# ScalarE alone casts the cell counts in all fourteen groups of a graph kernel's first dense pass

**Trace summary.** How to read it: one execution, slowest core, us unless ns; L and a number is a source line. 1 busy time by engine, 2 the same in 40 slices (tenths; PEclk the granted TensorE clock), 3 DMA queues, 4 the chain that set the end, 5 groups by cost and what they waited for, 6 DMA issues and landing times. The chain is left out here.

```text
span 10821.5 us, 232397 instructions
## 1 busy us (share of the span) xinstructions
PE 8015.4 (74%) x80215; PEld 7381.0 (68%) x80215; DVE 5254.4 (49%) x10728; ACT 3869.4 (36%) x3451; POOL 6148.5 (57%) x5186
## 2 busy tenths in 40 slices
PE   2566766660499999999992553343689999999999
PEld 1455555550388888888882552343689999999999
DVE  5555555532244444444444200000377777777777
ACT  0000000000011111111110574464556777777777
POOL 5577777756688888888887677777520010010100
PEclk7677677765666666666665786776899999999999
DMA  5444444534555555555552232232557778878788
GB/s 110 104 137 137 136 136 138 138 78 27 58 56 56 57 56 56 56 56 57 56 56 50 90 102 79 65 96 81 172 190 231 236 243 277 274 260 267 261 269 255
DMA packets 1492105, 1423.20 MB, mean 132 GB/s; under 512 B 1266139, under 2 KB 1278933, under 8 KB 1490933
## 3 DMA queue, kind: packets, MB, share of 16 engines
q1 hardware_dynamic: 1143858, 1273.82, 41.0%
q0 software_dynamic: 344496, 138.92, 12.7%
q10 hardware_dynamic: 3218, 2.40, 0.1%
HBM read 1129.10 MB, written 285.46 MB: 131 GB/s over the span
## 5 line engine op out<-in xcount | busy, mean ns | idle before, releaser
L1507 PE MATMUL ds_sums<-xp,ds_cnt 128*128 128x144 bf16 x54880 | 3586.0, 230 | 1052.0 <-ACT ds_cnt L1445 919.8
L1507 PEld LDWEIGHTS ds_sums<-xp,ds_cnt 128*128 128x128 bf16 x54880 | 3546.4, 100 | 1089.6 <-issue 1021.3
L2025 POOL DMA_INDIRECT scat<-e_sums,e_sidx x1568 | 2434.3, 1552 | 516.5 <-issue 374.2
L1421 ACT CAST ds_cnt<-ds_raw 128x3072 bf16<-128x3072 uint8 x784 | 2157.4, 2752 | 703.6 <-PE ds_sums L1507 700.5
L1741 DVE CAST ds_cnt<-ds_raw 128x4096 bf16<-128x4096 uint8 x784 | 1801.0, 2297 | 639.4 <-PE ds_sums L1507 582.7
L713 POOL DMA_INDIRECT p_rows<-tab_in,src_i x1568 | 1497.9, 955 | 573.9 <-issue 475.4
L1879 POOL DMA_INDIRECT adj<-cell_n,cell_at x1312 | 1301.6, 992 | 400.1 <-issue 400.1
L1445 ACT CAST ds_cnt<-ds_raw 128x7168 bf16<-128x7168 uint8 (+1 forms) x196 | 1051.0, 5430 | 756.4 <-DMA ds_raw<-adj 722.3
L2178 DVE TENSOR_SCALAR e_later<-e_sums,first_max,spare_id 128x4 f32<-128x4 f32 x392 | 115.7, 295 | 1452.5 <-DMA scat<-e_sums,e_sidx 1452.5
L2063 ACT COPY e_sums<-e_p_m 128x208 f32<-128x208 f32 x392 | 130.2, 332 | 1832.5 <-DMA scat<-e_sums,e_sidx 1278.9
L1577 DVE TENSOR_REDUCE ds_ring<-ds_sums 128x144 f32<-128x432 f32 x180 | 94.4, 553 | 1387.1 <-PE ds_sums L1507 1383.1
(11 more groups left out here) (388 smaller groups left out, 9751.1 us busy)
## 6 DMA issues: line engine op xcount, KB each, us to landing
ds_raw<-adj SPq DMA_DIRECT2D x980, 896.0 KB
adj<-OUT SPq DMA_DIRECT2D x392, 448.0 KB
e_wrow<-tab_rank SPq DMA_DIRECT2D x1568, 40.5 KB
e_attr<-in_edge_attr_dram SPq DMA_DIRECT2D x195, 160.0 KB
p_rows<-tab_in,src_i POOLq DMA_INDIRECT x1568
emb_edge<-p_rows SPq DMA_DIRECT2D x392, 64.0 KB, 1.8
adj<-cell_n,cell_at POOLq DMA_INDIRECT x1568
e_es<-emb_edge SPq DMA_DIRECT2D x196, 128.0 KB
```

Source lines behind the costliest of these rows:

```text
L1421: nc.scalar.copy(cnt[:, n % 2, TD:TB, :], raw[:, n % ABUF, TD:TB, :]).then_inc(s_ca, 1)
L1507: ins = nc.tensor.matmul(sums[:, j, (k - 3 * j) * XW:(k - 3 * j + 1) * XW], cnt[:, n % 2, b, k * P:(k + 1) * P], xp[:, t * TB + b, :], sta ...
L2025: nc.gpsimd.indirect_dma_start(out=L["scat"][j][:, :], out_offset=bass.IndirectOffsetOnAxis(ap=sidx[:, s, j:j + 1], axis=0), in_=sums[:, s ...
```

**Starting point.**

| what | value |
|---|---|
| time, median of 3 runs | 10832.01 us (10829.35 to 10833.35) |
| profiled execution, its own time | 10823.11 us |
| its span | 10821.5 us |
| TensorE matmul busy | 8015.4 us, 74% |
| VectorE busy | 5254.4 us, 49% |
| ScalarE busy | 3869.4 us, 36% |
| GpSimd busy | 6148.5 us, 57% |
| ScalarE casts of the first pass (L1445) | 196, the first at 6080.6 us, the last at 7839.1 us |
| VectorE casts of the first pass (L1812) | 42, the first at 7656.2 us, the last at 7839.1 us |

**Task.**

```python
def _graph_conv(x, src, dst, w_rel, w_root, b, num_nodes):
    agg = jax.ops.segment_sum(x[src], dst, num_segments=num_nodes)
    return agg @ w_rel + x @ w_root + b
src, dst = (edge_index[0], edge_index[1])
n = x.shape[0]
h = jax.nn.relu(_graph_conv(x, src, dst, w_rel1, w_root1, b1, n))
out = _graph_conv(h, src, dst, w_rel2, w_root2, b2, n)
...
x = _layernorm(x + _L2_gnn_ref(x, edge_index, L2_gnn_w_rel1, ...), axis=-1)
x = _layernorm(x + _L3_gnn_ref(x, edge_index, L3_gnn_weight, L3_gnn_bias), axis=-1)
```

**Modification.**

`AG` is 14, the number of groups. With `ACT_ONLY` at 14 instead of 11, ScalarE's cast covers the whole tile (`at` is 0) in all fourteen groups of the first pass. VectorE makes no cast there: it adds `14 * NT` to the semaphore `s_cd` at the start instead of `11 * NT`, TensorE waits for ScalarE's semaphore alone, and so do the loads of this pass. Passes 1 to 4 are as before.

```diff
--- before.py
+++ after.py
@@ -989,7 +989,7 @@
                 pool.wait_ge(s_put[s], 16 * RB * RSTEPS)
 
 
-ACT_ONLY = AG - 3
+ACT_ONLY = AG
 E0_PARTS, E0_READ, E0_STEPS = 4, 6, 7
 
 
```

**Forecast.** ScalarE's casts in the first pass's last three groups were taken to bound the path to the end: 69.3 us later plus 1 us for TensorE's last tile, so 10832 + 70 = 10902 us, range 10889 to 10914.

**Effect.** New time over old: 1.0089, so slower.

The changed kernel takes 10926.33 us (median of 4 runs, 10922.44 to 10933.36) where the kernel before takes 10832.68 us beside it: a ratio of 1.0089, 95% interval 1.0076 to 1.0101. That is 94 us slower, where 70 were forecast, and above the forecast's range. The profiled execution took 10922.44 us, its span 10920.8 us, against 10823.11 and 10821.5 us before.

What follows compares the result with a forecast made beforehand.

Steps and rivals of the forecast that it cites:

- ScalarE alone would set the pace: First pass, last three groups: TensorE waits for ScalarE, 42 casts x 6.07 = 255 us back to back from 7656.19.
- the way to end not slower: First pass: ScalarE keeps up, GpSimd sets the last group's start; 36 us paid against 42 won, 10826 us; within 0.2% 0.04.
- the earlier wait for the last scatter would be hidden: First pass, last group: its cells have landed by 7826, when ScalarE is free, so it follows without a gap.
- the forecast's term: End of the first pass: the last cast ends near 7911.1 instead of 7841.83, 69.3 us later.
- the last scatters would go out earlier: First pass, GpSimd: without VectorE's casts slowing scatters, the last cells land some 42 us earlier, near 7744.
- worth nothing: First pass: the last cells landing some 42 us earlier gains nothing while ScalarE is busy until 7826.
- The last tile of TensorE, 1 us: End of the first pass: 1 us added for TensorE's last tile at a lower granted clock.

**Why the direction was right and the size wrong.**

The main cause of the loss is ScalarE's pace. It casts a whole tile in 6.07 us, where the two engines together kept up with TensorE at 3.50 us per tile, and the last three groups of the first pass, 42 tiles, run back to back on the path to the next pass. In the measured kernels this loss, 106 us by the traces, was lessened by 37 us, as a wait of the kernel before was now hidden, and raised again by 36 us, as padding writes slowed the loads, which the forecast did not have. Measured by itself, on one chip and with the padding's writes spread so that they disturb nothing: the kernel before took 10797.44 us and the changed one 10900.12, 103 us more, and the traces show 254.9 us for the three groups against 148.9, 106 us more, where 42 x (6.07 - 3.50) gives 108.

- **That ScalarE alone would set the pace: right.** Outside the slow stretch TensorE waits for its casts, and each takes 6.07 us with the next, as forecast. So ScalarE did not keep up, and the way to end not slower that the forecast weighed against itself, 10826 us, fell. With VectorE back in the last group alone, that group took 48.8 us instead of 85.0.
- **That the earlier wait for the last scatter would be hidden: right.** The kernel before stood still for it: a scatter issued at 7749.16 landed 36.69 us later. The changed kernel's next cells are always in by the time ScalarE comes to them. This is why the forecast's term was 69.3 us and not 108. With the padding's writes spread, the three groups of the kernel before took 148.9 us instead of 185.6: the wait was worth 37 us.
- **That the last scatters would go out earlier: right.** The last one was issued at 7701.9 instead of 7749.2, 47 us earlier, where 42 were forecast, as VectorE's casts no longer stretch a scatter from 958 to 2483 ns. The Trainium skill, "SBUF — State Buffer", section "SBUF: two separate sides", calls the pair of ports that VectorE and GpSimd share an "exclusive lock", held for a whole instruction; the trace agrees, with 41 scatters at a median of 2483 ns beside casts of 2.29 us and none over 961 ns without them.
- **That this would be "worth nothing": wrong, and this is the step that failed.** The forecast held that cells landing earlier would change nothing while ScalarE was busy, and so took the last scatter's 36.69 us to land for a delay of the scatters alone. The last scatters hold the padding after the 200000 edges: 704 entries that each write one byte to a spare place, side by side. Beside these writes the loads crawl as well. In the kernel before, that stretch fell into a time with hardly a load to make; in the changed kernel it came 47 us earlier, into the middle of ScalarE's casts, whose loads then took 4.3 us per packet instead of 0.32. Four buffers did not cover it, and ScalarE stood still three times, 35.4 us in all. With the padding's bytes 1568 apart the three groups took 254.9 us instead of 290.6; with the five scatters of nothing but padding left out, 254.9 as well.
- **What the slow stretch also holds up: open.** In both kernels TensorE stopped within a tile that had been cast, for 20.25 us before the change and for 10.79 and 23.50 us after it, with no wait in the profile. These halts are gone in the changed kernel with the bytes spread and with the padding scatters left out. They may be waits for instructions: the one packet of the DMA queue named "instruction" that landed in that stretch took 11.4 us (23.8% of 16 engines in 7742 to 7745 us), where three took 1.1 us each with the bytes spread. No run shows it. The loads alone explain the 35.4 us, but TensorE's second halt ended only 3 us before the last slow load landed.
- **The last tile of TensorE, 1 us: too much, without weight.** The last sums were taken 3.8 us after ScalarE's last cast ended (7942.93 to 7946.77), and 4.2 us before the change (7841.83 to 7846.03). The granted clock of the last tile was 1.00 (2.4 GHz) after the change, so the lower clock that the 1 us stood for did not come.

So the sum is 69.3 forecast + 35.7 by the slow loads = 105 us in the three groups; less 3.8 us for their earlier start and 1.8 us after them, 99 us between the spans, and 94 us between the medians. A row that could have warned was there in the kernel before: a landing of 36.69 us for a scatter, when in the 30 us before it lands the stage shows a DMA share of 0.01. A latency that long with the engines idle asks what holds the writes, and what else it would hold.

```profile
7756.00:7786.00 30.00, 5.81 (x65) 5.62 (x65) 1.36 (x1) 1.81 (x1) 0.00 (x0) 0.65 0.01 1
```

(The kernel before, 7756 to 7786 us: busy times of TensorE, its weight loads, VectorE, ScalarE and GpSimd, then the granted clock, the DMA share and GB/s.)

That the bytes of one scatter lie side by side is shown to be the cause by the spread. Only two distances were run, 1 and 1568 bytes, so how near is too near is open, and so is what holds such writes up. The Trainium skill, "DMA: Bandwidth & Descriptors", section "Specifications", has it that transfers below 512 B become a read-modify-write; no run here shows whether these did. Size alone does not decide it here: the same one-byte writes 1568 bytes apart left no slow stretch.

**What to carry to other kernels.**

When a change moves a burst of small scattered writes in time, look up what they will land beside; a wait that is removed can be a disturbance that is moved. Give the padding entries of a scatter places far apart, or leave their scatters out: one changed line made the kernel before 0.45% faster (0.28 to 0.62%). And when a cast is handed to one engine, take its time per tile against the matmuls' over every group that runs without a pause, not only over the last.

**What was not expected of the hardware.**

- Scatters of one byte to 704 neighbouring bytes slowed loads of 7 KB packets from the same tensor from 0.32 to 4.3 us each in 7700 to 7740 us of the changed kernel, and, after some 3 us at 189 GB/s, to 1.7 us each in 7745 to 7757 us (86 packets at a share of 77.6%). With 64 such bytes the slow stretch was some 10 us.
- In 7700 to 7740 us the DMA engines count as 98.9% busy while they move 25 GB/s, so a high busy share is no sign of much traffic.
- In the kernel before, the last scatter took 36.69 us to land, and in the last 30 us of them the DMA engines' busy share was 0.01: the waiting isn't on the engines' record.
- TensorE stopped for 10.79, 23.50 and 20.25 us in the middle of cast tiles in the kernels before and after the change, and not at all in the same stage with the bytes spread or the padding scatters left out; the profile names nothing that it waited for.
